# A graph attention layer: edge masks transposed as pairs of f16 in one 32-bit word

## The diff under test

Two f16 of the mask, of neighbours 2w and 2w+1, are taken as one 32-bit word. PE transposes 128 x 128 words of f32 against the f32 identity: four for a unit in place of eight of f16, and ACT copies 128 x 1024 words in place of 128 x 2048 f16. In the transposed tile the two neighbours of a word lie side by side, so DVE's scalar_tensor_tensor reads and writes f16 at a stride of two elements, and the weights of the products are read at that stride. The 128 partitions of a row group now hold four consecutive nodes each, so that the order of the nodes on the two sides agrees; loads of x and stores of the output take 2 KB in a row from each partition. The transposes no longer stand in blocks of eight ahead of a unit's products: after every second product with pos comes one transpose, and the first waits there for the mask.

```diff
+    PAIR = 2 * P
+    WORDS = SLAB // 2
-        mask = [sb(f"mask{k}", [P, RB, SC * P], F16) for k in range(2)]
+        mask = [sb(f"mask{k}", [P, WORDS], F32) for k in range(2)]
+        mask_halves = [mask[k][:, :].bitcast(F16) for k in range(2)]
+        mask_words = [mask[k][:, :].rearrange("p (r w) -> p r w", r=RB) for k in range(2)]
...
+        edge_words = [x_edge[:, k * WORDS:(k + 1) * WORDS] for k in range(EB)]
...
-        psT = [ps(f"psT{k}", [P, SLAB], F16) for k in range(2)]
+        psT = [ps(f"psT{k}", [P, WORDS], F32) for k in range(2)]
...
-        adj_rows = adj.rearrange("(r p) m -> p r m", p=P)
-        x_rows = x.rearrange("(r p) d -> p r d", p=P)
-        out_rows = out.rearrange("(r p) d -> p r d", p=P)
+        adj_rows = adj.rearrange("(g p r) m -> p g r m", p=P, r=RB)
+        x_rows = x.rearrange("(g p r) d -> p g r d", p=P, r=RB)
+        out_rows = out.rearrange("(g p r) d -> p g r d", p=P, r=RB)
...
-                nc.scalar.activation(mask[k % 2][:, :, :], slab[k][:, :, :], ACT.Tanh,
+                nc.scalar.activation(mask_halves[k % 2].rearrange("p (r m) -> p r m", r=RB), slab[k], ACT.Tanh,
                                      bias=edge_bias[:, 0:1], scale=EDGE_GAIN).then_inc(mask_ready, 1)
...
-                nc.scalar.copy(edge[k % EB], psT[k % 2][:, :]).then_inc(edge_ready, 1)
+                nc.scalar.copy(edge_words[k % EB], psT[k % 2][:, :]).then_inc(edge_ready, 1)
...
                 for c in range(UC):
-                    at = slice(c * GROUP, (c + 1) * GROUP)
                     nc.vector.scalar_tensor_tensor(
-                        pos[u][:, at], s_row[:, bass.ds(g[0] * GROUP, GROUP)], neg_t[:, bass.ds(c0 + c, 1)],
-                        e[:, at], ALU.is_le, ALU.is_lt).then_inc(pos_ready, 1)
+                        pos[u][:, c:UW:UC], s_row[:, bass.ds(g[0] * GROUP, GROUP)], neg_t[:, bass.ds(c0 + c, 1)],
+                        e[:, c:UW:UC], ALU.is_le, ALU.is_lt).then_inc(pos_ready, 1)
...
-            def transposes(n, k, half, first):
-
-                if half == 0:
+            def turn_mask(n, k, wb, r, first):
+
+                if wb == 0 and r == 0:
                     pe.wait_ge(mask_ready, n + 1)
                     if not first:
                         pe.wait_ge(edge_ready, n - 1)
-                for c in range(half * UC, half * UC + UC):
-                    for r in range(RB):
-                        at = (c * RB + r) * P
-                        ins = nc.tensor.transpose(psT[k][:, at:at + P], mask[k][:, r, c * P:(c + 1) * P], ident_h[:, :])
-                if half == SU - 1:
+                at = (wb * RB + r) * P
+                ins = nc.tensor.transpose(psT[k][:, at:at + P], mask_words[k][:, r, wb:2 * P:2], ident[:, :])
+                if wb == SU - 1 and r == RB - 1:
                     ins.then_inc(psT_ready, 1)
 
-            def products(n, c0, u, begins, ends, taken):
+            def products(n, c0, u, begins, ends, taken, turns):
...
-                for c, r in by_block if begins or ends else by_chunk:
+                order = by_block if begins or ends else by_chunk
+                for i, (c, r) in enumerate(order):
...
-                    at = (c * RB + r) * P
-                    mask_of, values_of = (pos[u][:, at:at + P], neg[u][:, at:at + P]), V[:, bass.ds(c0 + c, 1)]
-
-                    mm(acc[r][:, 0:2 * C1], mask_of[0], values_of[:, :, 0:2, :], start=start, stop=False,
+                    at = slice(r * PAIR + c, (r + 1) * PAIR, UC)
+                    values_of = V[:, bass.ds(c0 + c, 1)]
+
+                    mm(acc[r][:, 0:2 * C1], pos[u][:, at], values_of[:, :, 0:2, :], start=start, stop=False,
                        skip_group_check=True)
+                    if turns is not None and i % 2 == 1:
+                        turn_mask(*turns, i // 2, False)
                     for k in (2, 3):
-                        ins = mm(acc[r][:, 2 * C1:3 * C1], mask_of[1], values_of[:, :, k, :], start=False,
+                        ins = mm(acc[r][:, 2 * C1:3 * C1], neg[u][:, at], values_of[:, :, k, :], start=False,
                                  stop=stop and k == 3, skip_group_check=True)
...
                 for k in range(2):
                     for i in range(SU):
-                        if not (begins and k == 0):
-                            transposes(g * SLABS + b * 2 + k, k, i, False)
-                        elif i == 0:
-
-                            for j in range(SU):
-                                transposes(g * SLABS + b * 2, 0, j, False)
                         u = k * SU + i
                         products(g * UNITS + b * UB + u - UB, b * (UC * UB) - UC * UB + UC * u, u,
-                                 begins and u == 0, False, taken)
+                                 begins and u == 0, False, taken, (g * SLABS + b * 2 + k, k, i))
```

More of the change, by code:

```diff
@@ L124, in gat_kernel @@
         gmax = sb("gmax", [P, NG], F32)
-        ident_h = sb("ident_h", [P, P], F16)
         scratch = sb("scratch", [P, VB * 2 * SC * C1], F32)
@@ L146, in gat_kernel @@
         rstd = sb("rstd", [P, RB], F32)
-        psT = [ps(f"psT{k}", [P, SLAB], F16) for k in range(2)]
+        psT = [ps(f"psT{k}", [P, WORDS], F32) for k in range(2)]
         acc = [ps(f"acc{r}", [P, 512], F32) for r in range(RB)]
-        p_xt = [psT[k][:, 0:2 * GROUP].bitcast(F32) for k in range(2)]
-        p_srow = [psT[k][:, 2 * GROUP:4 * GROUP].bitcast(F32) for k in range(2)]
+        p_xt = [psT[k][:, 0:GROUP] for k in range(2)]
+        p_srow = [psT[k][:, GROUP:2 * GROUP] for k in range(2)]
         p_wh = [[acc[2 * k][:, 0:2 * CW], acc[2 * k + 1][:, 0:2 * CW]] for k in range(2)]
@@ L215, in gat_kernel, with group_of @@
         pool_step = sem("pool_step")
-        adj_rows = adj.rearrange("(r p) m -> p r m", p=P)
-        x_rows = x.rearrange("(r p) d -> p r d", p=P)
-        out_rows = out.rearrange("(r p) d -> p r d", p=P)
+        adj_rows = adj.rearrange("(g p r) m -> p g r m", p=P, r=RB)
+        x_rows = x.rearrange("(g p r) d -> p g r d", p=P, r=RB)
+        out_rows = out.rearrange("(g p r) d -> p g r d", p=P, r=RB)
+        def group_of(m, g):
+            return m[:, bass.ds(g, 1), :, :].rearrange("p g r d -> p (g r) d")
         def path_of(eng):
@@ L232, in load_x @@
                     sp.wait_ge(xt_ready, b * XR + k - XR + 1)
-                sp.dma_start(x_nat[k], x_rows[:, bass.ds((b * XR + k) * RB, RB), :]).then_inc(x_landed[k], 16)
+                sp.dma_start(x_nat[k], group_of(x_rows, b * XR + k)).then_inc(x_landed[k], 16)
             for k in range(XR):
@@ L243, in load_slab @@
                     sp.wait_ge(mask_ready, g * SLABS + m - RING + 1)
-                sp.dma_start(slab[k][:, :, :],
-                             adj_rows[:, bass.ds(g * RB, RB), bass.ds(m * (SC * P), SC * P)]
+                sp.dma_start(slab[k], group_of(adj_rows, g)[:, :, bass.ds(m * (SC * P), SC * P)]
                              ).then_inc(slab_landed[k], 16)
@@ L261, in _ @@
                 sp.wait_ge(mask_ready, RING)
[L262 to L265, removed]
+                sp.dma_start(adj_row, adj_rows[:, 0, 0, :]).then_inc(row_landed, 16)
+                for r in range(1, RB):
+                    sp.wait_ge(scores_ready, r)
+                    sp.dma_start(adj_row, adj_rows[:, 0, r, :]).then_inc(row_landed, 16)
+                with sp.Fori(1, NG) as g:
+                    for r in range(RB):
+                        sp.wait_ge(scores_ready, g * RB + r)
+                        sp.dma_start(adj_row, adj_rows[:, bass.ds(g, 1), r, :]).then_inc(row_landed, 16)
             sp.wait_ge(out_stored, 16 * (NG + 1))
@@ L274, in _ @@
                                     base=0, pattern=[[-1, P]], channel_multiplier=1).then_inc(consts_ready, 1)
-            pool.wait_ge(consts_ready, 1)
-            nc.gpsimd.tensor_copy(ident_h[:, :], ident[:, :]).then_inc(consts_ready, 1)
             nc.gpsimd.memset(edge_bias[:, :], -EDGE_GAIN / 2).then_inc(consts_ready, 1)
@@ L469, in store @@
                 act.wait_ge(y_ready, g + 1)
-                act.dma_start(out_rows[:, bass.ds(g * RB, RB), :], y_out[:, :, :]).then_inc(out_stored, 16)
+                act.dma_start(group_of(out_rows, g), y_out[:, :, :]).then_inc(out_stored, 16)
             def load_res(g):
@@ L474, in load_res @@
                     act.wait_ge(res_ready, g)
-                act.dma_start(x_res[:, :, :], x_rows[:, bass.ds(g * RB, RB), :]).then_inc(x_res_landed, 16)
+                act.dma_start(x_res[:, :, :], group_of(x_rows, g)).then_inc(x_res_landed, 16)
             def group(g, first):
@@ L509, in last_group @@
                     act.wait_ge(y_ready, g + r + 2)
-                    act.dma_start(out_rows[:, g * RB + r:g * RB + r + 2, :], y_out[:, r:r + 2, :]).then_inc(out_stored, 16)
+                    act.dma_start(out_rows[:, g, r:r + 2, :], y_out[:, r:r + 2, :]).then_inc(out_stored, 16)
             with act.If(path_of(act) == 1):
@@ L797, in _ @@
```

(26 more changed lines are left out.)

## What the kernel has to compute

```python
Wh = x @ W
a1, a2 = a[:128, 0], a[128:, 0]
e = (Wh @ a1)[:, None] + (Wh @ a2)[None, :]
e = where(e > 0, e, 0.2 * e)              # leaky relu
e = where(adj > 0, e, -9e15)
h = elu(softmax(e, axis=1) @ Wh)
out = layernorm(x + h, axis=-1)
```

## Where the time went without the edit

| what | before |
|---|---|
| median of 3 runs | 1347.2 us (1345.03 to 1348.69) |
| profiled execution, span | 1344.1 us (its own record; no other time of that execution is kept) |
| busy over the span: PE, DVE, ACT, POOL | 1235.9 (92%), 1261.3 (94%), 1062.1 (79%), 253.1 (19%) us |
| busy between 100 and 1300 us: PE, DVE, ACT | 1149.96, 1155.24, 985.23 us of 1200 |
| granted TensorE clock between 100 and 1300 us | 1.00 |
| DMA share between 100 and 1300 us | 0.76 |
| PE waited for DVE's masks (line 654) | 50.7 us, 75 times |
| chain that ended last | DVE 38%, PE 37%, issue 16% |

### Profiler output for the unedited kernel

How to read it: one execution, slowest core, us unless ns; L and a number is a source line. 1 busy time by engine, 2 the same in 40 slices (tenths; PEclk the granted TensorE clock), 3 DMA queues, 4 the chain that set the end, 5 groups by cost and what they waited for, 6 DMA issues and landing times.

```text
span 1344.1 us, 45269 instructions
## 1 busy us (share of the span) xinstructions
PE 1235.9 (92%) x16771; PEld 1164.8 (87%) x16771; DVE 1261.3 (94%) x1912; ACT 1062.1 (79%) x774; POOL 253.1 (19%) x204
## 2 busy tenths in 40 slices
PE   8539999999999999999999999999999999999995
PEld 8539989888998988889898988989898899989884
DVE  4799999999999999999999999999999999999997
ACT  6468878878887787888788788878878887878873
POOL 0660021121202121120212112021211211121120
PEclk9859999999999999999999999999999999999997
DMA  6337777778677777768787777877777786777750
GB/s 175 109 101 224 237 217 221 220 222 241 202 233 218 226 226 217 236 209 230 208 235 214 227 225 218 236 214 228 220 229 225 208 247 200 235 218 221 224 162 17
DMA packets 160962, 281.33 MB, mean 209 GB/s; under 512 B 5168, under 2 KB 29872, under 8 KB 160944
## 3 DMA queue, kind: packets, MB, share of 16 engines
q1 hardware_dynamic: 143616, 272.65, 68.7%
q10 hardware_dynamic: 17328, 8.46, 2.1%
HBM read 276.89 MB, written 4.19 MB: 209 GB/s over the span
## 4 chain that ended last, share of the span: by engine, by line
DVE 38%; PE 37%; issue 16%; DVEq 4%; POOL 2%; ACT 2%; ACTq 1%; DMA 0%; POOLq 0%
DVE shared L650 31%; PE acc L904 15%; PE acc L901 14%; PE psT L884 6%; DVE shared L654 4%; POOL scratch L295 2%; DVEq L650 1%; PE acc L830 1%; DVE bn L678 1%; DVEq L653 1%; ACT rest_part L458 1%; DVE scratch L664 1%; DVEq L646 1%; DVEq L700 1%; PE psT L818 1%
## 5 line engine op out<-in xcount | busy, mean ns | idle before, releaser
L901 PE MATMUL acc<-values,shared 128*128 (+1 forms) x4096 | 964.9, 273 | 50.7 <-DVE shared L654 50.7
L904 PE MATMUL acc<-values,shared 128*128 (+1 forms) x8192 | 971.0, 222 | 0.0
L904 PEld LDWEIGHTS acc<-values,shared 128*128 128x128 f16 x8192 | 798.6, 98 | 60.3 <-issue 3.2
L650 DVE SCALAR_TENSOR_TENSOR shared<-s_row,neg_t,x_edge 128x512 f16<-128x512 f16 (+1 forms) x1024 | 793.0, 815 | 20.7 <-ACT x_edge L429 10.3
L429 ACT COPY x_edge<-psT 128x2048 f16<-128x2048 f16 x256 | 477.9, 1867 | 222.3 <-PE psT L884 179.7
L413 ACT ACTIVATE mask<-slabs,edge_bias 128x2048 f16<-128x2048 int32 x256 | 515.3, 2013 | 0.0
L901 PEld LDWEIGHTS acc<-values,shared 128*128 128x128 f16 x4096 | 402.6, 98 | 60.5 <-issue 60.5
L654 DVE TENSOR_TENSOR shared<-shared,x_edge 128x1024 f16<-128x1024 f16 x512 | 379.6, 741 | 17.5
L884 PE MATMUL psT<-ident_h,mask 128*128 128x128 f16 x4096 | 308.7, 220 | 36.1 <-ACT mask L413 36.1
L884 PEld LDWEIGHTS psT<-ident_h,mask 128*128 128x128 f16 x4096 | 252.1, 98 | 36.7 <-ACT mask L413 26.4
L327 POOL TENSOR_TENSOR scratch<-mean_wh,empty 128x512 f32<-128x512 f32 x15 | 15.6, 1039 | 577.3 <-DVE rden L673 577.3
(11 more groups left out here) (84 smaller groups left out, 335.8 us busy)
## 6 DMA issues: line engine op xcount, KB each, us to landing
slabs<-in_adj_dram SPq DMA_DIRECT2D x256, 1024.0 KB, 5.3
x_edge<-in_x_dram SPq DMA_DIRECT2D x16, 256.0 KB, 2.9
scratch<-in_x_dram ACTq DMA_DIRECT2D x16, 256.0 KB, 3.4
out_dram<-scratch ACTq DMA_DIRECT2D x15, 256.0 KB, 5.1
out_dram<-scratch ACTq DMA_DIRECT2D x2, 128.0 KB, 1.9
w_in<-in_L_gnn_W_dram ACTq DMA_DIRECT2D x1, 64.0 KB, 3.2
a_in<-in_L_gnn_a_dram ACTq DMA_DIRECT2D x1, 1.0 KB, 4.3
```

What stands on the lines that cost most here:

```text
L650: nc.vector.scalar_tensor_tensor(pos[u][:, at], s_row[:, bass.ds(g[0] * GROUP, GROUP)], neg_t[:, bass.ds(c0 + c, 1)], e[:, at], ALU.is_le, ...
L901: mm(acc[r][:, 0:2 * C1], mask_of[0], values_of[:, :, 0:2, :], start=start, stop=False, skip_group_check=True)
L904: ins = mm(acc[r][:, 2 * C1:3 * C1], mask_of[1], values_of[:, :, k, :], start=False, stop=stop and k == 3, skip_group_check=True)
```

## On the chip

The kernel now needs 4.8% more time.

The changed kernel takes 1411.5 us (1410.7 to 1412.2, 4 runs) against 1347.4 us before: a ratio of 1.0479, 95% interval 1.0464 to 1.0494, or 64 us slower. The span of the profiled execution is 1410.3 us, 66 us more.

The account below looks back on a forecast made before the run. PE and DVE were taken to share the main loop's bound. 10 us less of DVE waiting for ACT, a few us of PE and some from ACT's shorter queue made about 12 us less: 1335 us, range 1300 to 1385.

Parts of the forecast that it names:

- Some [time saved] from a shorter queue on ACT where the accumulators are evacuated between groups.: At the change of groups, ACT's shorter queue was to save some time, not sized alone, within about 12 us less.
- The last transpose comes some 1.4 us later, of which the shorter copy gives 0.9 back.: A slab's last transpose moves from its second unit's start to its end: latency of some 1.4 us, 0.9 recovered.
- 10 us less of DVE waiting for ACT.: In the main loop, DVE's waiting for ACT, 10.3 us before, was to shrink by 10 us.
- PE's work stays: four f32 transposes take 0.44 us, the eight f16 0.45.: Per unit, PE goes from 2.29 to 2.28 us, 5 us in all, provided the f32 weight load hides.
- DVE's stride of two costs nothing.: DVE keeps its instructions and sizes; at 815 ns for 512 elements the stride was expected to add no time.
- ACT's 240 us of relief go nowhere.: ACT's copy of 2048 f16 becomes 1024 words, saving about 240 us, mostly without gain since ACT is off the path.
- The strongest way to the other side: Slower strided weight loads or f16/f32 switching cost PE some 0.1 us a unit, 51 us in all; chance of slower 0.30.

## Review

### Why the prediction was wrong

The forecast was 1335 us, 12 us faster, with 1385 us as the upper bound; measured were 1411.5 us, 64 us slower. The main cause is the place of the transposes at the seam between groups: set one at a time among the last products, they hold back ACT's copy, the copy holds back the emptying of the accumulators that stands behind it in ACT's order, and PE stands idle 2.1 us at each of 15 seams. Behind that wait, or behind one of 1.7 us for masks some 11 us later, the clock falls to half. The sum from the trace is 31.5 us of waiting at seams, 26 us of clock (51 us at half), and 0.017 us x 512 = 9 us of longer units, 66 us of a span that grew by 66. That it meets the growth exactly is partly luck: PE's waits for masks in the loop were 6 us shorter (44.8 us for 50.7), so as much lies outside these rows. Some of it is in the first products behind a wait, which lie further apart (0.31 and 0.53 us from 775.67 on in the kernel after, elsewhere 0.23 and 0.34). The parts do not add up strictly either when one is taken away: emptying the accumulators ahead of the copy removed 12 us of waiting and all 26 us of clock and gave 31 us, not 38.

The steps, as the prediction put them:

- *"Some [time saved] from a shorter queue on ACT where the accumulators are evacuated between groups."* This is the step that failed. ACT's work per slab did get shorter, but its queue at the seam got later, since it runs in order and the copy ahead of the emptying waits for a transpose that had moved behind products. One swap of those two on ACT gave back 31 us, with the transposes left where they were.
- *The last transpose comes some 1.4 us later, of which the shorter copy gives 0.9 back.* The delay was seen, but weighed as an average and given no price. In the middle of a group PE has other products to do; at the seam, where it needs the accumulators back and used to have 16 transposes to fill the time, the delay is on the path. With the same placement and f16 masks, where the copy stays at 1.87 us, the kernel took 1464.9 us, 119 us over the one before.
- *10 us less of DVE waiting for ACT.* The wait rose instead, from 10.3 to 35.0 us: the copy is shorter, but it starts later, behind transposes that now come one by one (ACT's copies waited 489 us for them, 180 before).
- *PE's work stays: four f32 transposes take 0.44 us, the eight f16 0.45.* Off by a little: a unit took 2.30 us against 2.28, not 0.01 less. The 0.44 was read from a run of f32 transposes behind other f32 work. In a block between f16 products four take 0.52 us; one at a time they add 0.11 to 0.12 us each, 0.46 us in all. Here the new placement helps: with all transposes back in blocks the unit is 2.36 us, and the kernel still takes 1376.4 us, 30 us over the one before.
- *DVE's stride of two costs nothing.* Wrong in kind, small in size: the compares went from 815 to 863 ns, and reading and writing contiguously took 28 us off DVE's busy time, of which 9 us showed in the time where the clock stayed full.
- *ACT's 240 us of relief go nowhere.* Right: 218 us less of copying (477.9 to 259.5), and no gain.
- *The clock* was not in the sum at all, since the kernel before shows 1.00 throughout its loop. That kernel's margin was not visible in its own trace.
- *The strongest way to the other side, 1395 us, by weights that load slower at a stride of two or by f16 and f32 taking turns.* Right side, mostly the wrong way: products with strided weights stayed 0.23 us apart, and f16 and f32 in turns made a unit 0.02 us longer, not 0.1 (0.08 with the transposes in blocks).

What stays open: which waits of PE bring the clock down. In the changed kernel it fell after waits of 2.1 and 1.7 us; the kernel before has waits of up to 1.6 us in its loop and no fall. The same wait does not always do it: of the 15 waits of 2.1 us at seams, 8 were followed by a fall in the changed kernel and 6 in the one with DVE contiguous. Nothing was run to separate the length of a wait from the work around it.

### What to carry to other kernels

When work is moved within an in-order engine's stream, price it at the seams and not in the steady state: list what each engine has queued behind the moved instruction, and what the waiting engine has left to do in that time. A block of work that needs no result of the stage before it is worth keeping whole at such a seam, even where spreading it out makes the middle of the loop shorter. A kernel whose busiest engine has no slack can pay for a new wait twice, by the wait and by the clock behind it.

### What the runs showed of the hardware

- The clock fell in kernels that keep PE busy for nine tenths of the time: 0.98 on the mean of the changed kernel's loop, with 15 stretches of 3.4 us at 1.2 GHz, after waits of PE at a seam or for masks. It came back each time. In the kernel before and in the three variants that emptied the accumulators first or turned all masks in blocks it never fell after 100 us in the loop.
- The weight load of an f32 transpose took 197 ns on the mean in the changed kernel, that of an f16 one 98 ns in the kernel before. Four f32 transposes in a block between f16 products held PE for 0.52 us, 0.13 us each, and their four loads took 0.56 us together; one behind a product of 258 columns added 0.11 us. That the loads are what the block waits for fits these rows and was not tested. The Trainium skill, page "TensorE: Matmul & The Clock Gate", section "Weight-path perf modes — Fast Weight Load (FWL) and DoubleRow", says that the fast weight load is used for 128 weights of a type other than FP32, packed or strided; this trace agrees, with f16 weights at a stride of two leaving the products 0.23 us apart.
- DVE's scalar_tensor_tensor of 512 elements slowed by about 4% in quiet stretches with its f16 operands at a stride of two: pairs of 1.47 us against 1.41.
